# A layer norm inside an expert loop: full-width products with split squares instead of quadrant products

## The diff under test

The centering becomes one fp32 product of 128x128 by 512 columns, and moves ahead of the logits. The square of the centred values goes to SBUF in fp32; VectorE casts it to fp32r (high part), subtracts that to get the rest (low part), and TensorE sums two fp32r products with the mean matrix in one PSUM bank. These two products move from behind the first chunk of hidden units to behind the third. The logarithm and exponential move from behind ScalarE's third ReLU to behind its fourth. Of the two norm banks one now holds the centred values, the other the variance.

```diff
@@ names
+        squares, mean_r = sb("squares", [128, 2, PCOLS], F32R), sb("mean_r", [128, 128], F32R)
+        high_ready, low_ready = sem("high_ready"), sem("low_ready")
+        centered, spread = L.banks[:, 0, :], L.banks[:, 1, :]
+        whole = lambda a: a[:, :, :].rearrange("p h c -> p (h c)")
@@ TensorE
+                def variance(n):
+                    pe.wait_ge(low_ready, n + 1)
+                    at_least(pe, L.log_ready, n)
+                    pe.matmul(spread[:, :], mean_r[:], squares[:, 0, :], start=True, stop=False)
+                    pe.matmul(spread[:, :], mean_r[:], squares[:, 1, :], start=False,
+                              stop=True).then_inc(L.variance_ready, 1)
+
                 def step(t, k):
                     n, i, m, f = t, t - 1, t - 2, t - 3
+                    if exists(n, NT):
+                        at_least(pe, L.square_ready, n)
+                        pe.matmul(centered[:, :], G.center_m[:], stream[:, ds(n * S4, S4), :], start=True,
+                                  stop=True).then_inc(L.centered_ready, 1)
                     if exists(i, NT):
...
                         mm.then_inc(logit_made, 1)
-                    if exists(n, NT):
-                        pe_quad_center(pe, G, L, n, lambda a, b: stream[quad(a), ds(n * S4 + b * (S4 // 2), S4 // 2), :])
...
                         up(0)
-                        if exists(n, NT):
-                            pe_quad_variance(pe, G, L, n)
...
                         for ck in range(2, FCH):
                             down(ck - 2)
                             up(ck)
+                            if ck == 2 and exists(n, NT):
+                                variance(n)
@@ ScalarE
+                def square(n):
+                    act.wait_ge(L.centered_ready, n + 1)
+                    at_least(act, low_ready, n)
+                    act.activation(whole(L.square), centered[:, :], ACT.Square).then_inc(L.square_ready, 1)
...
-                            if ck == 2 and exists(n, NT):
-                                act_quad_rstd(act, L, n)
+                            if ck == 3 and exists(n, NT):
+                                rstd(n)
@@ VectorE
+                dve.tensor_copy(mean_r[:], G.mean_m[:])
...
                         at_least(dve, down_made, m)
                         relu(range(0, 1))
+                    if exists(n, NT):
+                        dve.wait_ge(L.square_ready, n + 1)
+                        at_least(dve, L.variance_ready, n)
+                        dve.tensor_copy(squares[:, 0, :], whole(L.square)).then_inc(high_ready, 1)
+                        dve.wait_ge(high_ready, n + 1)
+                        dve.tensor_tensor(squares[:, 1, :], whole(L.square), squares[:, 0, :],
+                                          ALU.subtract).then_inc(low_ready, 1)
                     if exists(i, NT):
 
                         dve.tensor_tensor(logit[:, :], hit[:, :], tie[:, :], ALU.mult).then_inc(tied_ready, 1)
```

More of the change, by code:

```diff
@@ L1580, in _, with rstd @@
                 act.preload_act_table_set("natural_log_exp_and_others")
+                def square(n):
+                    act.wait_ge(L.centered_ready, n + 1)
+                    at_least(act, low_ready, n)
+                    act.activation(whole(L.square), centered[:, :], ACT.Square).then_inc(L.square_ready, 1)
+                def rstd(n):
+                    act.wait_ge(L.variance_ready, n + 1)
+                    at_least(act, L.rstd_ready, n)
+                    act.activation(L.logvar[:, :, :].rearrange("p h c -> p (h c)"), spread[:, :], ACT.Ln,
+                                   bias=L.eps).then_inc(L.log_ready, 1)
+                    act.wait_ge(L.log_ready, n + 1)
+                    at_least(act, L.norm_done, n)
+                    act.activation(L.rstd[:, :, :], L.logvar[:, :, :], ACT.Exp, scale=-0.5).then_inc(L.rstd_ready, 1)
                 def step(t, k):
@@ L1584, in step @@
                     if exists(n, NT):
-                        act_quad_square(act, L, n)
+                        square(n)
                     if exists(m, NT):
```

## The computation

```
x = layernorm(h)                        # mean and variance over 64 features, eps 1e-5
idx = argmax(x @ router_w.T + router_b)  # 32 experts
y = relu(x @ W1[idx] + b1[idx])          # 16 hidden units
h = h + relu(y @ W2[idx] + b2[idx])
```

## Baseline

| | before |
|---|---|
| median of 3 runs | 1780.71 us (1777.04 to 1782.06) |
| profiled execution, time | 1776.77 us |
| profiled execution, span | 1774.9 us |
| TensorE (PE) busy | 1453.5 us, 82% of the span |
| VectorE (DVE) busy | 994.8 us, 56% |
| ScalarE (ACT) busy | 836.5 us, 47% |
| expert stage, 1470 to 1710 us: PE busy in each 40 us | 39.24 us, granted clock 1.00 |
| the same, DVE busy | 22.0 to 22.3 us |
| the same, ACT busy | 14.8 to 15.2 us |

### One profiled run, no edit

How to read it: one execution, slowest core, us unless ns; L and a number is a source line. 1 busy time by engine, 2 the same in 40 slices (tenths; PEclk the granted TensorE clock), 3 DMA queues, 4 the chain that set the end, 5 groups by cost and what they waited for, 6 DMA issues and landing times. The chain is left out here.

```text
span 1774.9 us, 29747 instructions
## 1 busy us (share of the span) xinstructions
PE 1453.5 (82%) x9688; PEld 760.8 (43%) x9713; DVE 994.8 (56%) x2925; ACT 836.5 (47%) x1347; POOL 324.1 (18%) x347
## 2 busy tenths in 40 slices
PE   3444444589998879998699986999899989999998
PEld 1111111573333764443356554566566633333332
DVE  5311111138998257887567774899645545555554
ACT  0222222126675127776688883666533333333332
POOL 4776773000000000000200002333155200000000
PEclk8555555798999889999699996999989979999999
DMA  2233423220000210000200000111100000000000
GB/s 60 48 69 73 92 52 84 63 65 1 1 2 1 74 44 2 1 2 1 75 2 2 2 2 10 47 48 48 39 0 0 0 3 22 19 18 24 18 18 30
DMA packets 60292, 51.70 MB, mean 29 GB/s; under 512 B 8894, under 2 KB 53063, under 8 KB 59964
## 3 DMA queue, kind: packets, MB, share of 16 engines
q1 hardware_dynamic: 53792, 43.79, 8.7%
q0 software_dynamic: 6400, 6.57, 1.9%
HBM read 28.52 MB, written 13.36 MB: 24 GB/s over the span
## 5 line engine op out<-in xcount | busy, mean ns | idle before, releaser
L499 POOL DMA_INDIRECT e_rows<-in_item_emb_dram,e_ids_tile x200 | 189.4, 947 | 75.6 <-issue 55.3
L660 PE MATMUL c_po<-region,c_toep 100*100 (+3 forms) x1024 | 121.6, 281 | 39.6 <-DMA c_toep<-lag_kernels 25.0
L792 ACT ACTIVATE f_g<-f_pf,gelu_b 128x400 f32<-128x400 f32 x256 | 138.9, 600 | 17.7 <-PE f_pf L736 15.8
L1631 DVE TENSOR_SCALAR x_hm<-x_pf,x_b 128x512 f32<-128x512 f32 x100 | 75.1, 751 | 117.9 <-PE x_pf L1534 117.9
L660 PEld LDWEIGHTS c_po<-region,c_toep 100*100 100x100 f32 (+1 forms) x1024 | 118.2, 176 | 43.0 <-DMA c_toep<-lag_kernels 21.8
L1590 ACT ACTIVATE x_hm<-x_pf,x_b 128x512 f32<-128x512 f32 x100 | 68.7, 687 | 130.1 <-PE x_pf L1534 130.1
L539 PE MATMUL e_pz<-ident,e_rows 128*128 128x128 f32 x100 | 27.8, 433 | 121.8 <-DMA e_rows<-in_item_emb_dram,e_ids_tile 120.5
L736 PE MATMUL f_pf<-f_z,d1c 64*64 64x400 f32 x1024 | 118.4, 535 | 0.0
L1534 PE MATMUL x_pf<-x_xn,x_w1c 64*128 64x512 f32 x400 | 113.9, 646 | 0.0
L838 DVE BATCH_NORM_STATS2 f_stats<-conv_out 100x6 f32<-100x64 f32 x512 | 108.5, 220 | 0.0
L1541 PE MATMUL x_po<-x_hm,x_w 128*64 128x512 f32 x400 | 107.0, 616 | 0.0
(11 more groups left out here) (257 smaller groups left out, 3151.5 us busy)
## 6 DMA issues: line engine op xcount, KB each, us to landing
c_toep<-lag_kernels SPq DMA_DIRECT2D x32, 314.1 KB
tokens<-e_x SPq DMA_DIRECT2D x25, 256.0 KB, 2.3
out_dram<-x_outs SPq DMA_DIRECT2D x25, 256.0 KB
r_wa<-expert_w SPq DMA_DIRECT2D x64, 64.5 KB, 1.9
r_wb<-expert_w SPq DMA_DIRECT2D x64, 64.5 KB, 1.8
e_rows<-in_item_emb_dram,e_ids_tile POOLq DMA_INDIRECT x200
expert_w<-in_r_w_dram SPq DMA_DIRECT2D x1, 2193.0 KB, 7.8
e_dft<-in_dft_dram SPq DMA_DIRECT2D x1, 315.6 KB
```

The source lines that it names most:

```text
L499: pool.indirect_dma_start(rows[:, k, q * HID:(q + 1) * HID], None, D["item_emb"], bass.IndirectOffsetOnAxis(ap=ids_tile[:, k, q:q + 1], ax ...
L660: mm = pe.matmul(po[k][bank][0:NJ, (2 * po_par + ch) * NB:(2 * po_par + ch + 1) * NB], toep[0:rows, k, 2 * bank + ch, a:a + SEQ - 1:2], G. ...
L792: act.activation(g[:, n % 2, 2 * ck + par, :], pf[2 * ck + par][:, 0:COLS], ACT.Gelu, bias=G.gelu_b[:, layer, ck:ck + 1]).then_inc(gelu_do ...
L1631: dve.tensor_scalar(hm[:, 1, ck, :], pf[1][:, :], b1[:, ck:ck + 1], 0.0, ALU.add, ALU.max).then_inc(relu1, 1)
```

## A guess before measuring

TensorE was taken to bound the expert stage (busy 39.24 of 40 us). 0.4 + 0.7 + 0.55 = 1.65 us for each of 23 turns, 38 us, plus 1 or 2 us in the fill, gave 1819 us, range 1805 to 1833.

## Measured

Slower: a run takes 2.0% more time than it did.

| | before | after |
|---|---|---|
| median of 6 runs | 1780.97 us (1777.04 to 1787.18) | 1815.90 us (1812.54 to 1820.30) |
| ratio after / before | | 1.0196, 95% interval 1.0174 to 1.0218 |
| profiled span | 1774.9 us | 1815.4 us |
| first product of the expert stage starts at | 1418.92 us | 1424.85 us |
| expert stage, from there to the end | 356.0 us | 390.6 us |

A forecast was written before the change was run, and what follows sets the result against it.

The forecast's parts named there:

- TensorE bounds the stage, and each addition is paid in every one of 23 turns: Expert stage: TensorE busy 39.24 of 40 us, so work or waits added to its stream cost once per full turn.
- Centering: TensorE's stream: a full fp32 product of about 1.05 us replaces four quadrants of 0.66 us, plus 0.4 us a turn.
- Variance: TensorE behind chunk 2: two fp32r products of about 0.7 us with nothing to hide, plus 0.7 us, less about 0.1.
- The saving behind the first chunk: TensorE behind chunk 0: removing the 0.66 us quadrants wins about 0.1 us, as they hid a first-ReLU wait of 0.43.
- Cast and subtraction: VectorE between first and second ReLU: 1.15 us of work delays the second, chunk 2 starts about 0.6 us later; 0.55 summed.
- The later root ends ahead of its use: VectorE's scaling is needed only after two `down` chunks, transposes and centering, over 4 us on, so the later root is in time.
- Filling the pipeline: The fill ahead of the full turns of the expert stage: 1 or 2 us more.
- The way to a faster kernel: Full product no dearer than quadrants, fp32r pair 0.3 us cheaper, ReLU in time: turn 0.3 us shorter, 1774 us; faster 0.03.
- the sum: Added time per expert-stage turn: 0.4 + 0.7 + 0.55 = 1.65 us, 38 us over 23 turns.

## Afterwards

### Why the prediction was right, and where its terms were off

The prediction was 1819 us in a range of 1805 to 1833, slower with a chance of 0.94; measured were 1815.9 us, for 1781.0 before. The loss is 1.40 us in each turn of the expert loop, which went from 13.44 to 14.84 us, and it has three causes of unlike size:

1. **VectorE's cast and subtraction in front of its second ReLU, 0.59 us of the 1.40.** This is the largest cause. With these two instructions moved behind the second ReLU and nothing else changed, the turn was 14.25 us and the kernel took 1800.9 us. TensorE refills the two PSUM banks of the hidden units only when both ReLUs have emptied them, so it waited 0.51 to 0.60 us ahead of the third chunk of hidden units; with the move it did not wait there at all.
2. **The variance product moved out of the place where it filled a wait.** In the kernel before, with this product and the root moved and nothing added, the turn grew by 0.37 us, the kernel took 1790.4 us, and a wait of 0.33 us for the first ReLU appeared ahead of the second chunk.
3. **One full fp32 centering product, ahead of the logits, in place of four concurrent quadrants.** Put alone into the kernel before it added 0.27 us (kernel 1787.5 us): 0.96 us of the stream for 0.60, less 0.10 us that the logits became shorter behind it.

The rest of the 1.40 us is 0.09 us that the second and third cause cost together beyond their sum, and 0.08 us, most of it the pair of fp32r products (0.67 us) for the quadrants (0.60 us). Of the first cause's 0.59 us, 0.40 show where only the cast and subtraction are added to the kernel before (1789.6 us); 0.18 us more come up where the variance is late as well, as TensorE then reaches the third chunk sooner and only waits there. These 0.18 us need both parts and could be counted with either.

Step by step:

- **"TensorE bounds the stage, and each addition is paid in every one of 23 turns": right.** 23 x 1.40 = 32.2 us of the stage's 34.6 us. In the steady turns the granted clock stayed at 1.00, so no part of the 1.40 us is a slower clock. The first full turn is another matter, see the filling below.
- **Centering, forecast +0.4, measured +0.27.** The price had been taken as busy time from the state-space stage, 1.10 us a product, and brought down to 1.05 for a clock of 0.87. That reading of the clock was wrong: 0.87 is the mean from 1390 to 1430 us, which takes in the half clock behind the stage, and 46 of the 50 records stand where the granted clock is 1.00:

```profile
L145 PE MATMUL s_variance<-s_square,mean_m x46: 592/594/596, 1299.6 to 1408.4; 128*128 128x512 f32 x46
```

What made the price too high is that busy time counts the overlap with the next product: in the changed kernel, at a clock of 1.00, the centering shows 1.12 us of busy time and 0.96 us to the next start, where the quadrants show 0.66 and 0.60. The shorter logits had not been seen. The Trainium skill, "TensorEngine Tiling (Array Packing)", Key Properties, says that tiles of the array work independently. The trace before agrees: eight quadrant records of 402 ns, 3.2 us in sum, were done in 0.66 us. That concurrency is what the full product gave up.

- **Variance, forecast +0.7, measured +0.54 by itself and +0.72 with the 0.18 us that it costs only together with cast and subtraction.** The 0.54 us are 0.37 for the place, 0.09 for its interplay with the moved centering, 0.08 for the pair and rounding. The pair takes 0.67 us of the stream, close to the forecast 0.7. The saving behind the first chunk had been put at 0.1 us and then at nothing, as lost in the wait for the second ReLU. The loss is real, it is the 0.18 us. The saving was sized too small: the turn without a norm waits 0.43 us for a product of 0.60, which leaves 0.17 us, and with the product moved and nothing added it was 0.23 us (0.60 less 0.37).
- **Cast and subtraction, forecast +0.55, measured +0.40 where they alone are added and +0.59 in the changed kernel.** The agreement with 0.59 is luck in part. The forecast was a delay of the second ReLU: it should end 3.95 us after the first began, for 3.36 before (its own numbers, 1.15 us of new work less 0.53 us idle, give 3.98). It ended 3.72 us after, and 3.81 in every other turn, which is 0.36 to 0.45 us late and not 0.6. The lengths were right, 0.42 and 0.69 us, but VectorE's instructions start closer together than they are long: the two new ones take 1.06 us from start to start, and the ReLU starts 0.34 us behind the last step of the expert choice, which is 0.42 long. The rest up to 0.59 is again the 0.18 us shared with the variance. The Trainium skill, "VectorE: DVE Perf Modes", section "The TRN2 errata — SBUF-src ops pay a fixed extra latency per instruction", gives (N + 151) / 0.96 ns for an fp32 `tensor_tensor`, 691 ns for 512 columns; the trace has 692 ns for the subtraction.
- **"The later root ends ahead of its use": right in that it costs nothing, but far tighter than the "over 4 us" forecast.** VectorE's scaling, which reads the root, waits 1.29 us for it and ends at 1607.56 us, 1.07 us ahead of the logits (1608.63) that read the scaled tile. No product of TensorE waits for that tile in the steady turns.
- **Filling the pipeline, forecast 1 or 2 us, measured 2.4 with emptying it: near only by luck.** Filling it became 0.9 us shorter and emptying it 1.0 us longer. The 2.4 us are what the first full turn grew beyond its 1.40, 18.27 us for 14.47, at a mean granted clock of 0.69 for 0.87; the prediction had no term for the clock.
- **The way to a faster kernel was named as needing three things at once.** All three are measured not to hold: the full product costs more than the quadrants, the pair costs 0.67 us for 0.60, and the second ReLU came late.

So the sum, 1.65 us a turn, was 0.25 us too high, 5.8 us over 23 turns: 0.13 through the centering, and 0.12 through variance, cast and subtraction together (1.25 forecast, 1.13 measured). VectorE's 56% busy share told nothing of this loss: it idles 1.67 us ahead of its third ReLU, and the same 1.1 us of work that costs 0.59 us a turn ahead of the second costs less than 0.1 us ahead of the third.

### What to carry to other kernels

A product that stands between a producer and a wait for another engine may be free there. Before moving it, look for a turn of the trace that lacks it (at the loop's end, say) and read what wait appears. Place new work on a partly idle engine by what hands over next, not by its busy share: go along the engine's own order and put it in front of an instruction that is reached with time to spare. When several parts of a change lean on the same wait, their costs do not add up (here 1.04 us alone, 0.27 more in pairs); only a run of two parts together shows it. And look up the clock of the very stretch from which a price is taken, and take the price from start to start.

### What the runs showed of the hardware that was not expected

- Eight small fp32 logit products (128x64) took 1.03 us of TensorE's stream behind the transposes and choice products, and 0.93 to 0.94 us behind a full 128x128 fp32 product. Why was not tried.
- Where TensorE waits for a ReLU that VectorE's own steps have made late, turns alternate between two lengths, 14.74 and 14.94 us in the changed kernel and 13.80 and 13.89 us with only cast and subtraction added. VectorE's program is a loop of two turns, TensorE's is unrolled. The kernel before, where TensorE never waits for VectorE in the steady turns, has 13.44 to 13.45 us in all. With the variance alone moved, TensorE waits 0.33 us in each turn for a ReLU that starts as soon as its product is there, and the turns do not alternate (13.80 to 13.82 us). The trace shows where the time goes: the last step of the expert choice starts 0.46 us behind the step before it in one turn and 0.54 us in the next, two turns of the changed kernel:

```profile
1613.31 0.42 DVE L1686 TENSOR_REDUCE x_first<-x_logit 128x8 f32<-128x256 f32 x1
1613.77 0.42 DVE L1689 TENSOR_TENSOR x_onehot<-x_logit,x_first 128x256 bf16<-128x256 f32 x1
...
1628.16 0.42 DVE L1686 TENSOR_REDUCE x_first<-x_logit 128x8 f32<-128x256 f32 x1
1628.70 0.43 DVE L1689 TENSOR_TENSOR x_onehot<-x_logit,x_first 128x256 bf16<-128x256 f32 x1
```

The kernel before has the same 0.45 and 0.55 us, hidden in VectorE's idle time. In the changed kernel the first ReLU, too, starts 0.55 and 0.65 us behind the step ahead of it. TensorE's two waits follow, 0.38 and 0.51 us in one turn, 0.48 and 0.60 in the next. Why every other pass is later was not tried.

- At the start of the expert stage, behind TensorE's first waits, the granted clock fell to 0.50 in all eight traces, and it came back to 1.00 for good only in the first full turn, in which TensorE hardly waits. How long that took differed from trace to trace, and with it the length of this turn, 14.5 to 19.2 us.
